# A scatter-add placed ahead of the inward sums in a four-layer graph network

## The chip, the cores and the metric

The kernel runs on one core of one Trainium2 chip. The metric is the device time of one execution in microseconds (us). The core has TensorE (PE, its weight loads PEld), VectorE (DVE), ScalarE (ACT), GpSimd (POOL) and SyncE (SP); SyncE and ScalarE issue plain DMAs, GpSimd the indirect ones (gathers and scatters), and 16 DMA engines carry them all.

## The reference

A graph of 6250 nodes with 128 features and 106250 edges, sorted by target `dst`, passes through four layers; each adds its result to x and begins with a layer norm and a relu.

- Layer 0, attention: `e = leaky_relu(s_src[src] + s_trg[dst])`, a softmax of e over the edges of each target, and the sum of `h[src]` weighted by it.
- Layer 1, gated: `a_in = mean over edges into a node of feat_in[src]`, `a_out = mean over edges out of a node of feat_out[dst]`, then a GRU cell. Both means are taken on h and multiplied by the weights afterwards.
- Layer 2, relations: means by target and edge type (7 types), times a weight matrix of each type.
- Layer 3, attention with edge features, four heads.

The change concerns layers 0 and 1. `a_out` is the sum against the sort order: rows of h go to `src`, which is random.

## The kernel before

Edges lie in 831 tiles of 128, nodes in 50 blocks of 128. A step is one pair of tile and block; there are 880 (the list of steps holds 49 tiles that straddle two blocks, and padding). `self.blk` and `self.til` hold block and tile of each step and are loaded into registers, eight at a time. Stages follow one another with a barrier between (`end_phase`). In a stage every engine runs its own loop over the steps (`steps`), in turns of U = 16 with groups of B = 4; each part of such a loop has a lag in steps, so `(3, row)` does row for step n - 3. Engines wait for one another by semaphores (`hold`). The order on each engine is the order written; no planner is in it.

*Set-up* (`prepare`). SyncE loads the tile numbers, ScalarE the whole of x and waits for it, GpSimd gathers rows of indices (L293, and seven at L297), and VectorE makes the step lists and the per-step index columns `rel`, `srcf` (source of each edge of a step) and `typ`.

*Attention of layer 0* (`gat_edges`). GpSimd gathers a row of 136 numbers (128 features, 8 scores) for each edge of each of the 831 tiles, into a ring of 64 tiles (`gather_tiles`, L690), with at most eight in flight. TensorE adds in PSUM the target's score (L908) and, through the identity matrix, the gathered one (L910); VectorE masks them (L966), takes the running maximum by a chain of short instructions with TensorE (L832, L845), ScalarE makes the exponentials (L941), VectorE scales each step's row (L989), TensorE sums by target (L926), VectorE adds the sum to the block (L859).

*Inward sums* (`gather_sum("in_sum", kinds=True)`). GpSimd gathers 831 tiles of h (L690); VectorE makes the selection matrix (L752) and the one-hot of types (L1224); TensorE multiplies (L1183, L1189); VectorE adds (L1261). The selection matrices are stored to memory for layer 3 (L1167). Two side jobs run here: ScalarE zeroes eight tables `t_out` in 16 transfers of about 1.7 MB, spread over the stage (L1152); and VectorE counts for each edge the earlier edges of its step with the same source (L1235, into `self.ahead`), from `t_srcrow`, which SyncE loads as 220 transfers of 256 KB (L736).

*Averages* (`mean_in`). Divides by counts, and turns `ahead` into the scatter's row numbers `sidx`: the source where no earlier edge has it, a dump row elsewhere.

*Scatter* (`scatter_out`). Per step TensorE takes the rows of the target block (L1390), ScalarE copies them (L1371), TensorE joins edges of equal source (L1399), ScalarE copies the sums (L1380), and GpSimd adds them into table `t_out[r % 8]` by an indirect DMA with add (L1348), each waiting for the one eight before it. VectorE builds the two matrices (L745, L1413) and, after waiting for the scatter that used the same slot, copies four row numbers (L1422).

*Reading back* (`mean_out`). SyncE loads the eight tables in 16 halves of 1.7 MB (L1445) into a buffer, VectorE copies and adds them (L1458, L1461) and divides (L1466 to L1470).

Then come the products of layer 1, the GRU, layer 2, and layer 3, whose loop gathers with another helper, `gather_steps` (L718): one row per edge of every step, 880 gathers, indices from `srcf`, no limit of eight.

## Time and profile before

| what | us |
|---|---|
| median of 3 runs (7319.26 to 7326.31) | 7320.61 |
| the profiled execution | 7330.56 |
| its span, first to last instruction | 7328.8 |
| PE busy, share of the span | 4974.0 (68%) |
| DVE busy | 4006.0 (55%) |
| ACT busy | 1560.7 (21%) |
| POOL busy | 4765.4 (65%) |

A share of busy time is an average over stages that different engines limit. Times in the rows below count from the span's start. Where a row of the timeline has a bracket, the engine sat idle before it for so long, until the instruction behind the arrow.

### The profile page before, as it was taken

The page shows a single profiled execution, that of the slowest core. Times are in us where ns is not written, and L with a number is a line of the kernel's source. Part 1 is how long each engine was busy: PE and PEld are TensorE (multiplying, and loading weights), DVE is VectorE, ACT ScalarE, POOL GpSimd, SP SyncE. Part 2 cuts the span into 40 slices and gives each one's busy share as a digit, 9 for nine tenths or more (in the row PEclk, how much of TensorE's full clock was granted, in tenths as well). Part 3 has the DMA queues.
Part 4 walks back from the last instruction along what each step waited for, and adds up shares of the span by engine and source line. Part 5 has one row for each costly group of instructions (what it writes and reads, how often), then busy time and mean ns, then how long its engine had stood idle before and what let it go on. Part 6 is the DMA issues. An engine that isn't in the chain of part 4 may idle for free. (4 is left out here: it accounts for less than half of the span.)

```text
span 7328.8 us, 139448 instructions
## 1 busy us (share of the span) xinstructions
PE 4974.0 (68%) x23150; PEld 4489.2 (61%) x23151; DVE 4006.0 (55%) x12484; ACT 1560.7 (21%) x3946; POOL 4765.4 (65%) x4270
## 2 busy tenths in 40 slices
PE   3999999937777764555554534688777757777665
PEld 2988888837777764444444432347777756666564
DVE  7555555565555551111111116676666667888888
ACT  3000000010000002222222213430000006666664
POOL 0776666517777768888888870017777755777774
PEclk9999999965555556656666656885555559999998
DMA  2433333316666656666666664045565535666665
GB/s 64 102 93 86 86 86 87 81 54 185 179 187 187 188 159 108 109 107 108 109 107 108 109 97 129 6 164 159 155 158 155 158 108 168 195 198 198 193 194 151
DMA packets 791771, 966.43 MB, mean 132 GB/s; under 512 B 116384, under 2 KB 475168, under 8 KB 791616
## 3 DMA queue, kind: packets, MB, share of 16 engines
q1 hardware_dynamic: 502384, 645.86, 28.9%
q0 software_dynamic: 235136, 287.46, 23.2%
q10 hardware_dynamic: 54096, 31.69, 1.6%
q14 instruction: 136, 1.11, 0.0%
q8 instruction: 19, 0.31, 0.0%
HBM read 722.35 MB, written 242.20 MB: 132 GB/s over the span
## 5 line engine op out<-in xcount | busy, mean ns | idle before, releaser
L1348 POOL DMA_INDIRECT t_out<-two_sums,aux x880 | 1367.9, 1554 | 301.8 <-issue 170.8
L690 POOL DMA_INDIRECT aux<-t_rel,aux x831 | 835.4, 1005 | 787.5 <-DVE aux L1208 534.6
L690 POOL DMA_INDIRECT two_sums<-t_gat,two_sums x831 | 825.3, 993 | 583.2 <-DVE h_norm L989 246.1
L718 POOL DMA_INDIRECT two_sums<-t_sent,two_sums x880 | 906.4, 1030 | 364.4 <-issue 340.0
L1390 PE MATMUL so_pe<-h_norm,aux 128*128 x1760 | 569.9, 427 | 813.6 <-DVE aux L745 813.6
L690 POOL DMA_INDIRECT aux<-t_h,aux x831 | 821.1, 988 | 437.1 <-DVE aux L1208 176.9
L1390 PEld LDWEIGHTS so_pe<-h_norm,aux 128*128 128x128 f32 x1760 | 468.4, 322 | 870.9 <-issue 870.9
L1183 PE MATMUL in_sum_p<-aux 128*128 x1760 | 687.2, 494 | 362.9 <-POOLq L689 318.7
L1183 PE MATMUL rel_sum_p<-aux 128*128 x1760 | 685.5, 494 | 132.6 <-POOLq L689 110.8
L1422 DVE COPY aux<-scatter_rows 128x4 int32 (+1 forms) x220 | 40.4, 184 | 1296.0 <-DMA t_out<-two_sums,aux 1296.0
L926 PE MATMUL ge_po<-h_norm 128*128 128x136 f32 x1760 | 703.8, 505 | 57.6 <-DVE h_norm L989 55.0
L1183 PEld LDWEIGHTS in_sum_p<-aux 128*128 128x128 f32 x1760 | 465.0, 325 | 390.9 <-issue 388.5
L1198 PEld LDWEIGHTS rel_sum_p<-inverse_counts,two_sums 128*128 128x128 f32 x1760 | 470.9, 328 | 164.1 <-issue 163.9
L1183 PEld LDWEIGHTS rel_sum_p<-aux 128*128 128x128 f32 x1760 | 468.5, 326 | 152.1 <-issue 148.6
L1399 PE MATMUL so_pc<-two_sums 128*128 128x136 f32 x1760 | 560.4, 421 | 1.2 <-ACT two_sums L1380 1.2
L926 PEld LDWEIGHTS ge_po<-h_norm 128*128 128x128 f32 x1760 | 469.7, 328 | 86.4 <-issue 39.8
L1815 PE MATMUL ae_po<-two_sums 128*128 128x132 f32 x1760 | 404.6, 316 | 169.7 <-DVE acc L859 162.6
L910 PE MATMUL ge_pe<-two_sums,ident 128*128 x1760 | 505.7, 361 | 1.3 <-POOLq L689 1.3
L908 PEld LDWEIGHTS ge_pe<-target_scores,two_sums 128*128 128x128 f32 x1760 | 492.0, 335 | 17.9 <-issue 17.5
L1261 DVE TENSOR_TENSOR acc<-acc,in_sum_p 128x135 f32 x880 | 256.9, 292 | 439.4 <-PE in_sum_p L1189 434.6
L1380 ACT ACTIVATE two_sums<-so_pc 128x136 f32<-128x136 f32 x880 | 248.2, 282 | 1160.4 <-PE so_pc L1399 1085.2
L1198 PE MATMUL rel_sum_p<-inverse_counts,two_sums 128*128 x1760 | 414.6, 310 | 104.9 <-DVE two_sums L745 90.2
(289 smaller groups left out, 10526.4 us busy)
## 6 DMA issues: line engine op xcount, KB each, us to landing
two_sums<-t_relrow SPq DMA_DIRECT2D x440, 256.0 KB
two_sums<-t_srcrow SPq DMA_DIRECT2D x220, 256.0 KB
t_sel<-aux SPq DMA_DIRECT2D x220, 256.0 KB
aux<-t_relrow SPq DMA_DIRECT2D x220, 256.0 KB
aux<-t_srcrow SPq DMA_DIRECT2D x220, 256.0 KB
t_selT<-two_sums SPq DMA_DIRECT2D x220, 256.0 KB
two_sums<-t_selT SPq DMA_DIRECT2D x220, 256.0 KB
two_sums<-in_edge_t SPq DMA_DIRECT2D x880, 64.0 KB
```

What stands on the lines that cost most here:

```text
L690: nc.gpsimd.indirect_dma_start(rows[:, r % R, :], None, table, bass.IndirectOffsetOnAxis(idx[:, r:r + 1], 0))\
L718: self.nc.gpsimd.indirect_dma_start(rows[:, at.k % R, :], None, table, bass.IndirectOffsetOnAxis(idx[:, at.k:at.k + 1], 0))\
L908: nc.tensor.matmul(e, self.matrix(selT, at.k), self.strg[:, bass.ds(b, 1), :], start=True, stop=False)
L910: nc.tensor.matmul(e, self.ident[:], rows[:, bass.ds(t % R, 1), D:D + H], start=False, stop=True)\
L926: nc.tensor.matmul(psO[at.k % 4][:, 0:D + H], self.matrix(sel, at.k), vals[:, at.k, :], start=True, stop=True).then_inc(q["summed"], 1)
L1183: m = nc.tensor.matmul(o[:, 0:D], self.matrix(sel, at.k), rows[:, bass.ds(t % R, 1), :].rearrange("p o d -> p (o d)"), start=True, stop=True)
L1198: nc.tensor.matmul(psW[k // B][:, (k % B) * 8:(k % B + 1) * 8], self.matrix(selT, k), self.inv[:, bass.ds(b, 1), :], start=True, stop=True ...
L1261: v.tensor_tensor(a, a, psO[at.k % len(psO)][:, 0:width], ALU.add).then_inc(q["added"], 1)
L1348: nc.gpsimd.indirect_dma_start(self.t_out[r % TABLES], bass.IndirectOffsetOnAxis(idx[:, r:r + 1], 0), sums[:, r, :], None, compute_op=ALU. ...
L1390: nc.tensor.matmul(psE[k // B][:, (k % B) * D:(k % B + 1) * D], self.matrix(selT, k), self.hn[:, bass.ds(b, 1), :], start=True, stop=True) ...
L1399: nc.tensor.matmul(psC[at.k % 4][:, 0:136], self.matrix(same, at.k), vals[:, at.k, :], start=True, stop=True).then_inc(q["joined"], 1)
L1815: nc.tensor.matmul(psO[at.k // 2 % 2][:, j:j + D + H], self.matrix(sel, at.k), z[:, at.k, :], start=True, stop=True).then_inc(q["summed"], 1)
```

## The change

1. The zeroing of the tables moves from the inward sums into the set-up, on ScalarE's queue behind the load of x, all 16 transfers without a wait between them. The source of zeros and its semaphore live through the whole program.
2. Layer 0 gathers by `gather_steps`: a row for every step, 880 instead of 831. The gathered scores are added by VectorE, eight steps at once, no longer by TensorE; the mask is a second addition; scaling is done in place for four steps at once; the lags change, the loop is written in units of 64.
3. The scatter stage stands ahead of the inward sums. It counts the equal sources itself, out of the matrix `same`, and makes the row numbers in three instructions per four steps. GpSimd waits for the zeroing before the first scatter.
4. `mean_out` goes. In each of the 55 turns of the inward sums SyncE loads one block of each of the eight tables, and VectorE sums the eight, divides and writes the block's average (`outward`); the last five turns do blocks 0 to 4 again.
5. The inward sums lose the counting and the loads of `t_srcrow`; `mean_in` loses the row numbers.

```diff
+        self.nought = self.sb("nought", [P, 136])
+        self.zeroed = self.nc.alloc_semaphore("tables_zeroed")
...
+                act.wait_ge(blanked, 1)
+                for k, a, b in self.pieces_zeroed():
+                    act.dma_start(self.t_out[k].rearrange("(b p) d -> p b d", p=P)[:, a:b, :],
+                                  self.nought[:].rearrange("p (o d) -> p o d", o=1).broadcast_to([P, b - a, 136]))\
+                        .then_inc(self.zeroed, 16)
...
+                v.memset(self.nought[:], 0.0).then_inc(blanked, 1)
...
-        Q, R = U, 64
-        q = {k: self.sem(f"ge_{k}") for k in ("idx", "selT", "target", "logit", "leaky", "exped", "cc", "scaled",
-                                              "sel", "summed", "added", "ready", "order", "passed")}
+        Q, R = U, STEPS_IDX
...
-                self.gather_tiles(pool, self.t_gat, rows, R, idx, q["idx"], q["scaled"], gathered, q["order"])
+                self.gather_steps(pool, self.t_gat, rows, idx, q["idx"], q["summed"], gathered, q["issued"])
...
-                def target(at, b, t):
-                    j, k = at.k // 8, at.k % 8
+                def target(at, b):
+                    j, k = at.k // 8 % 2, at.k % 8
                     hold(pe, q["selT"], at.n + 1)
                     if k == 0:
-                        hold(pe, q["logit"], at.turn * 2 + j - 1)
-                    e = psE[j][:, k * H:(k + 1) * H]
-                    nc.tensor.matmul(e, self.matrix(selT, at.k), self.strg[:, bass.ds(b, 1), :], start=True, stop=False)
-                    pe.wait_ge(q["order"], (t & TOP) + 1)
-                    nc.tensor.matmul(e, self.ident[:], rows[:, bass.ds(t % R, 1), D:D + H], start=False, stop=True)\
-                        .then_inc(q["target"], 1)
+                        hold(pe, q["logit"], at.uses(8) - 1)
+                    nc.tensor.matmul(psE[j][:, k * H:(k + 1) * H], self.matrix(selT, at.k),
+                                     self.strg[:, bass.ds(b, 1), :], start=True, stop=True).then_inc(q["target"], 1)
...
+                        hold(pe, q["scaled"], at.n + B)
...
+                    if at.k % 8 < 7:
+                        return
+                    half, k = at.k % Q // 8, at.k - 7
+                    hold(dve, q["target"], at.n + 1)
+                    for g in range(2):
+                        hold(dve, gathered[k // B + g], at.uses(R) * 64 + 64)
+                    if half == 0:
+                        hold(dve, q["exped"], self.batch(at, Q))
+                    now = lg[:, half * 8:half * 8 + 8, :]
+                    v.tensor_tensor(now, psE[at.k // 8 % 2][:, 0:8 * H].rearrange("p (s h) -> p s h", h=H),
+                                    rows[:, k:k + 8, D:D + H], ALU.add).then_inc(q["logit"], 1)
+                    hold(dve, q["logit"], at.uses(8) + 1)
+                    v.tensor_tensor(now, now, self.spread(off[:, bass.ds(at.n - 7, 8)], H), ALU.add)\
+                        .then_inc(q["masked"], 1)
...
-                def scale(at, t):
-                    if at.k % B == 0:
-                        hold(dve, q["exped"], at.uses(B) + 1)
-                    v.tensor_tensor(vals[:, at.k, 0:D].rearrange("p (h f) -> p h f", h=H),
-                                    rows[:, bass.ds(t % R, 1), 0:D].rearrange("p o (h f) -> p (o h) f", h=H),
-                                    vals[:, at.k, D:D + H].rearrange("p (h o) -> p h o", o=1).broadcast_to([P, H, F]),
-                                    ALU.mult).then_inc(q["scaled"], 1)
+                def scale(at):
+                    if at.k % B < B - 1:
+                        return
+                    k = at.k - B + 1
+                    hold(dve, q["exped"], self.batch(at, Q) + 1)
+                    vals = rows[:, k:k + B, 0:D].rearrange("p s (h f) -> p s h f", h=H)
+                    v.tensor_tensor(vals, vals, rows[:, k:k + B, D:D + H].rearrange("p s (h o) -> p s h o", o=1)
+                                    .broadcast_to([P, B, H, F]), ALU.mult).then_inc(q["scaled"], B)
...
-                self.steps(dve, [(0, front), (1, logit), (3, row), (4, low), (17, select), (21, scale, self.til),
-                                 (24, add, self.blk)], begin=(IDX - 2 * U) // U)
+                self.steps(dve, [(0, front), (1, logit), (3, row), (4, low), (18, select), (19, scale),
+                                 (27, add, self.blk)], unit=R)
...
-            if kinds:
-                @block.scalar
-                def _(act):
-                    act.wait_ge(q["cleared"], 1)
-
-
-                    pieces = [(k, a, b) for k in range(TABLES)
-                              for a, b in ((0, s.nb // 2), (s.nb // 2, s.nb + 1))]
-                    for n, (k, a, b) in enumerate(pieces):
-                        if n:
-                            act.wait_ge(q["summed"], n * s.steps // (len(pieces) + 1))
-                        act.dma_start(self.t_out[k].rearrange("(b p) d -> p b d", p=P)[:, a:b, :],
-                                      nought[:].rearrange("p (o d) -> p o d", o=1)
-                                      .broadcast_to([P, b - a, 136])).then_inc(zeroed, 16)
-                    act.wait_ge(zeroed, 16 * len(pieces))
...
+                    elif at.k == 0:
+                        for i in range(each):
+                            n = at.turn * each + i
+                            hold(sp, q["table_part"], n)
+                            for k in range(TABLES):
+                                sp.dma_start(tables[:, k, :], self.t_out[k].rearrange("(b p) d -> b p d", p=P)
+                                             [bass.ds(n % s.nb, 1), :, :].rearrange("o p d -> p (o d)"))\
+                                    .then_inc(q["table_in"], 16)
...
-                self.steps(sp, [(0, numbers), (4, store)])
+                self.steps(sp, [(0, numbers), (4, store)] if means else [(4, store), (0, numbers)])
...
-                    if kinds:
-                        if at.k % B == 0:
-                            hold(dve, landed[at.k // B], at.turn * 16 + 16)
-                        hold(dve, q["ahead"], at.n + 1 - B)
-                        col = bass.ds(at.n, 1)
-                        v.scalar_tensor_tensor(same[:, at.k % B, :], self.matrix(row, at.k), self.srcf[:, col],
-                                               lower[:], ALU.is_equal, ALU.mult, accum_out=self.ahead[:, col])\
-                            .then_inc(q["ahead"], 1)
...
+                def outward(at):
+
+                    if at.k:
+                        return
+                    for i in range(each):
+                        n = at.turn * each + i
+                        one = bass.ds(n % s.nb, 1)
+                        hold(dve, q["table_in"], (n + 1) * 16 * TABLES)
+                        hold(dve, q["table_done"], n)
+                        v.tensor_reduce(whole[:], tables[:].rearrange("p k d -> p d k"), AX.X, ALU.add)\
+                            .then_inc(q["table_part"], 1)
+                        hold(dve, q["table_part"], n + 1)
+                        v.tensor_scalar(self.gout[:, one], whole[:, 135:136], 1.0, None, ALU.min).then_inc(q["table_sum"], 1)
+                        v.tensor_scalar(few[:, 0:1], whole[:, 135:136], 1.0, None, ALU.max).then_inc(q["table_sum"], 1)
+                        hold(dve, q["table_sum"], 2 * n + 2)
+                        v.reciprocal(few[:, 1:2], few[:, 0:1]).then_inc(q["table_count"], 1)
+                        hold(dve, q["table_count"], n + 1)
+                        v.tensor_scalar(self.aux2[:, one, 0:D].rearrange("p o d -> p (o d)"), whole[:, 0:D], few[:, 1:2],
+                                        None, ALU.mult).then_inc(q["table_done"], 1)
...
+                    self.steps(dve, [(0, front), (B, add, self.blk), (12, outward)], begin=begin)
...
-                do(v.tensor_scalar(dump[:], self.pidx[:], float(nb * P), None, ALU.add))
-                do(v.tensor_scalar(f[:, 0:s.steps], self.ahead[:, 0:s.steps], 0.0, None, ALU.is_equal))
-                do(v.tensor_scalar(t[:, 0:s.steps], self.srcf[:, 0:s.steps], dump[:, 0:1], None, ALU.subtract))
-                do(v.tensor_tensor(t[:, 0:s.steps], t[:, 0:s.steps], f[:, 0:s.steps], ALU.mult))
-                do(v.tensor_scalar(t[:, 0:s.steps], t[:, 0:s.steps], dump[:, 0:1], None, ALU.add))
-                do(v.tensor_copy(self.sidx[:, 0:s.steps], t[:, 0:s.steps]))
...
+    def pieces_zeroed(self):
+
+        half = self.s.nb // 2
+        return [(k, a, b) for k in range(TABLES) for a, b in ((0, half), (half, self.s.nb + 1))]
...
+                pool.wait_ge(self.zeroed, 16 * len(self.pieces_zeroed()))
...
+                    if at.k % B == 0:
+                        hold(dve, q["same"], at.n + B)
+                    hold(dve, q["ahead"], at.n + 1 - B)
+                    v.scalar_tensor_tensor(earlier[:, at.k % B, :], self.matrix(same, at.k), 1.0, lower[:], ALU.mult,
+                                           ALU.mult, accum_out=ahead[:, at.k:at.k + 1]).then_inc(q["ahead"], 1)
...
-                    hold(dve, scattered[at.k], at.turn * 16, go if at.k % B == B - 1 else None)
+
+                    hold(dve, scattered[at.k], at.turn * 16)
                     if at.k % B == B - 1:
-                        k = at.k - at.k % B
-                        v.tensor_copy(idx[:, k:k + B], self.sidx[:, bass.ds(at.n - B + 1, B)]).then_inc(q["idx"], B)
+                        k, cols = at.k - at.k % B, bass.ds(at.n - B + 1, B)
+                        hold(dve, q["ahead"], at.n + 1)
+                        v.tensor_scalar(first[:], ahead[:, k:k + B], 0.0, None, ALU.is_equal).then_inc(q["first"], B)
+                        hold(dve, q["first"], at.n + 1)
+                        v.scalar_tensor_tensor(place[:], self.srcf[:, cols], dump[:, 0:1], first[:], ALU.subtract,
+                                               ALU.mult).then_inc(q["row"], B)
+                        hold(dve, q["row"], at.n + 1)
+                        v.tensor_scalar(idx[:, k:k + B], place[:], dump[:, 0:1], None, ALU.add).then_inc(q["idx"], B)
...
-    def mean_out(self):
-
-        nc, s = self.nc, self.s
-        nb = s.nb
-        half = nb // 2
...
+            self.scatter_out()
+            self.end_phase()
             self.gather_sum("in_sum", self.t_h, self.src, kinds=True)
             self.end_phase()
             self.mean_in()
-            self.end_phase()
-            self.scatter_out()
-            self.end_phase()
-            self.mean_out()
...
```

## Rows read from the trace of the kernel before

**Rows 1.** The head of the page of the kernel before: span, instructions.

```profile
span 7328.8 us, 139448 instructions
```

**Rows 2.** Single lines: times, ns min/median/max, first and last start in us.

```profile
L690 POOL DMA_INDIRECT two_sums<-t_gat,two_sums x831: 938/944/1468, 176.6 to 1441.4; - x167
...
L690 POOL DMA_INDIRECT aux<-t_h,aux x831: 940/944/7742, 1619.3 to 2699.7; - x167
...
L1348 POOL DMA_INDIRECT t_out<-two_sums,aux x880: 1553/1553/1822, 2734.3 to 4368.7; - x176
...
L718 POOL DMA_INDIRECT two_sums<-t_sent,two_sums x880: 940/944/1473, 6089.5 to 7262.9; - x176
```

**Rows 3.** The timeline, us: start, duration; last addition of the attention loop.

```profile
1534.28 0.30 DVE L859 TENSOR_TENSOR acc<-acc,ge_po 128x136 f32 x1 [0.57 <-DVE acc L859]
```

**Rows 4.** Groups of instructions, 400 to 1200 us: busy us, mean ns | idle before.

```profile
L690 POOL DMA_INDIRECT two_sums<-t_gat,two_sums x507 | 504.7, 995 | 295.7 <-DVE h_norm L989 184.3 <-issue 104.6 <-DMA two_sums<-t_gat,two_sums 5.8
L926 PE MATMUL ge_po<-h_norm 128*128 128x136 f32 x1049 | 422.8, 507 | 32.6 <-DVE h_norm L989 31.3
...
L989 DVE TENSOR_TENSOR h_norm<-two_sums,h_norm 128x128 f32<-128x128 f32 x523 | 150.3, 287 | 127.5 <-issue 125.6
```

**Rows 5.** The timeline of TensorE in the attention loop.

```profile
1009.71 0.80 PE L926 MATMUL ge_po<-h_norm 128*128 128x136 f32 x2
...
1010.59 0.58 PE L910 MATMUL ge_pe<-two_sums,ident 128*128 x2
1011.02 0.80 PE L926 MATMUL ge_po<-h_norm 128*128 128x136 f32 x2
```

**Rows 6.** Groups of instructions in the inward sums, 1700 to 2700 us.

```profile
L690 POOL DMA_INDIRECT aux<-t_h,aux x774 | 758.3, 980 | 243.1 <-issue 145.8 <-DMA aux<-t_h,aux 56.1 <-PE in_sum_p L1189 41.1
...
L1235 DVE SCALAR_TENSOR_TENSOR two_sums<-two_sums,src_f 128x128 f32<-128x128 f32 x820 | 284.8, 347 | 0.0
```

**Rows 7.** The timeline in the scatter stage.

```profile
3509.76 1.55 POOL L1348 DMA_INDIRECT t_out<-two_sums,aux  x1 [0.30 <-DMA t_out<-two_sums,aux]
3509.79 0.17 DVE L1422 COPY aux<-scatter_rows 128x4 int32 x1 [5.58 <-DMA t_out<-two_sums,aux]
...
3510.39 0.68 DVE L1413 TENSOR_TENSOR two_sums<-aux,src_f 128x512 f32<-128x512 f32 x1
```

**Rows 8.** The timeline from the tables' loads to the next stage.

```profile
4378.09 88.00 SPq L1445 DMA_DIRECT2D two_sums<-t_out  x16
...
4486.31 0.35 SPq L612 DMA_DIRECT2D a<-in_W_in_t  x1
```

**Rows 9.** Groups of instructions in layer 3, 6200 to 7200 us.

```profile
L718 POOL DMA_INDIRECT two_sums<-t_sent,two_sums x747 | 772.2, 1034 | 227.8 <-issue 205.9 <-DVE two_sums L1847 21.9
...
L1904 DVE TENSOR_TENSOR two_sums<-two_sums 128x512 f32<-128x512 f32 x187 | 128.1, 685 | 0.0
```

**Rows 10.** Busy us (and count) of PE, PEld, DVE, ACT, POOL, clock, DMA, GB/s.

```profile
400.00:800.00 400.00, 365.92 (x1626) 356.08 (x1625) 223.76 (x787) 20.05 (x80) 257.11 (x259) 1.00 0.36 88
```

**Rows 11.** DMA queues of the page: packets, MB, share of 16 engines.

```profile
q10 hardware_dynamic: 54096, 31.69, 1.6%
```

**Rows 12.** The line that loads the tables: ns min/median/max of its issue.

```profile
L1445 SPq DMA_DIRECT2D two_sums<-t_out x16: 359/360/3687, 4378.1 to 4465.7; - x16
```

**Rows 13.** DMA queues from 1757 to 1763.5 us, during one zeroing.

```profile
q10 hardware_dynamic: 2753, 1.50, 90.4%
...
q0 software_dynamic: 71, 0.13, 6.8%
```

**Rows 14.** The timeline of the set-up: VectorE's conversion, next stage's first instruction.

```profile
36.01 1.46 DVE L395 TENSOR_SCALAR acc<-acc,h_norm 128x128 f32<-128x128 int32 x7 [1.67 <-DMA acc<-in_tile_rows,h_norm]
...
48.12 1.28 ACT L447 ACT_TABLE_LOAD   x1 [47.31 <-PEq L164]
```

**Rows 15.** The timeline in layer 3: a gather beside VectorE's scaling.

```profile
6630.84 0.68 DVE L1904 TENSOR_TENSOR two_sums<-two_sums 128x512 f32<-128x512 f32 x1
6630.89 1.45 POOL L718 DMA_INDIRECT two_sums<-t_sent,two_sums  x1 [0.30 <-issue]
```

165 lines of the change are left out of this document (59 added, 106 removed).

## The prediction, made before the changed kernel was run

> **What bounds the kernel now.** I read the stretches first, then first and last start of each stage's gathers, then what ends the idle time inside a stage. Nearly all of the 7328.8 us [rows 1] lies in four loops over 830 to 880 steps. In the attention loop of layer 0 GpSimd issues 831 gathers from 176.6 to 1441.4, 1.52 us each, though one takes 0.944 by the median; the last addition of the loop is at 1534.3 [rows 2, 3]. In 800 us of it GpSimd is idle 295.7 us, 184.3 of them behind VectorE's scaling (L989), and TensorE does 1049/2 = 524.5 steps, 1.525 us each [rows 4]. TensorE's own step, undisturbed, is 1.31 us (1009.71 to 1011.02), 0.43 of it the pair of L910 that adds the gathered scores [rows 5]. So here the consumers bound, not the gathers. In the inward sums it is the other way round: 831 gathers from 1619.3 to 2699.7 are 1.30 us each [rows 2], and a gather there is 0.980 busy plus about 0.30 of issue with TensorE waiting for it [rows 6]. The scatters run from 2734.3 to 4368.7, 1.859 us apiece, 1.553 plus 0.30, never longer by the median [rows 2, 7]. Then 4378.09 to 4486.31 is only the reading back and averaging of the eight tables [rows 8].
>
> **The change part by part.** All terms are against the profiled execution, 7330.6 us around a span of 7328.8; the median of the runs shown is 7320.6, 10 lower.
>
> *Reading back, removed from its own stage.* The stretch from the first load to the first instruction of the next stage goes: 4486.3 - 4378.1 = -108 us, one barrier in it [rows 8]. In its place stand, per 16 steps of the inward sums (about 20 us), eight loads on SyncE and five short VectorE instructions, the longest over 8 x 136 elements; an instruction over 512 elements takes 0.69 us [rows 9], so some 1.4 us for that one and 2.5 for the five. What hides them is VectorE's gap: it loses 16 x 0.347 = 5.6 us in the same 16 steps [rows 6]. SyncE queues the loads twelve steps before VectorE wants them. Uncovered, 55 x 2.5 = 138 us would come back.
>
> *Six instructions of the averaging stage* over 880 columns go. Between the last gather at 2699.7 and the first scatter at 2734.3 [rows 2] lie 35 us, with landing, averages over 6400 columns and the scatters' fill; the six are a small part. Ends 0 and -10, I take -4.
>
> *Inward sums.* GpSimd bounds them before and after, so losing VectorE work and 220 loads of 256 KB gives only what they take from a gather: 980 ns on the mean against 944 by the median [rows 2, 6]. With 970 and 0.30: 830 x 1.273 = 1057, plus the 7 us of the one long first gather (7742 ns), against 1080 now: about -16; the zeroing that now stops the other queues for a while goes too, but the tables' loads come. I take -12. Ends: -45 (all gathers at 0.944) and +20 (one more microsecond lost in a third of the 55 turns).
>
> *Attention loop.* Removed: L910's pair on TensorE and the step-by-step scaling on VectorE with its second list of register loads; added: 49 gathers (880 for 831). TensorE: 1.31 - 0.43 = 0.88 us a step, near 1.0 with the running maximum. VectorE: busy 223.76 us in 400 us, that is 0.854 a step over 262 steps [rows 10]; sixteen scalings of 0.287 become four of 0.685, the length of the same operation on 512 elements in layer 3 (L1904) [rows 4, 9]: 0.854 - 0.116 + 0.03 for two additions of the mask = 0.77. Both are under GpSimd's step, so the gathers become the bound, as in layer 3, where exactly this helper runs at 880 gathers from 6089.5 to 7262.9, 1.335 us each, with VectorE busier than here [rows 2, 9]. A gather there is 1.034 busy on the mean, in the inward sums 0.980. I take 1.015 + 0.303 = 1.318, as this loop has three large VectorE instructions per four steps (two selections and the scaling), between the one and the four of those loops: 880 x 1.318 = 1160. The tail after the last gather shrinks from 93 us (1441.4 to 1534.6), a backlog of 64 tiles, to landing, one running maximum and some 16 steps of 0.5 to 0.9: 22. So 176.6 + 1160 + 22 = 1359 for 1535: -176. Ends: 0.944 a gather and a tail of 15, -246; 1.034 and 35, -146.
>
> *Zeroing the tables, moved into the set-up.* 16 transfers on ScalarE's queue, 28.4 MB of that queue's 31.69, which took 1.6% of 16 engines for 7328.8 us, 117 us of all sixteen [rows 11]. Now they lie 60 us apart in a loop of 1080 us; then they stand back to back behind the load of x. The zeroing alone is 117 x 28.4 / 31.69 = 105 us, 6.6 apiece. Two things make it show. First the issue: of two loads of 1.7 MB in a row the second held its issuer for 3.687 us (median 0.360) [rows 12], so 16 take ScalarE 15 x 3.7 to 15 x 6.6 us, 55 to 98, after x's load; and ScalarE must reach the barrier that ends the set-up, at 48 us now [rows 14]. Second the starving: in 6.5 us of one zeroing its queue had 90.4% of the engines and moved 1.50 MB, the gathers' queue 0.13 MB, 20 GB/s [rows 13]. The set-up needs 8 gathers of rows, 1.4 MB; at 20 GB/s they take 70 us, unless the zeroing is over, at about 12 (x, at the same rate) + 105 = 117. VectorE takes up the last of them at 36.01 now, and the next stage begins 12 us later [rows 14]. Both roads lead to an end of the set-up near 105 for 48: +58. Ends: +15 and +100 (all of it behind the zeroing).
>
> The Trainium skill, DMA: Bandwidth & Descriptors, section Issuing engines are not separate DMA queues, says that transfers of all issuers run on the same 16 engines and interleave; sharing of that kind would make the set-up's own transfers last about twice as long, +20 us. The row of the zeroing shows 90.4% against 6.8%, so I go by the row and keep the fair split as a rival.
>
> *Scatter, now ahead of the inward sums.* Per step VectorE gets the count of earlier equal rows (0.347) and per four steps three short instructions in place of one copy; in all some 3.5 us per 7.4 (0.69 and 0.5 for the selections, 4 x 0.35 and the reading of its sum, the short ones), in the gap that it now spends waiting. Behind its wait for a scatter stand only the later steps' own work, at least 10 steps ahead of GpSimd. The fill before the first scatter grows by some 2 us. Every scatter took 1553 ns, also beside L1413, which reads SBUF twice [rows 2, 7], but gathers beside such instructions do not: one of 1.45 us began just after L1904 had started [rows 15]. VectorE is released by a scatter's landing, so its phase stays; I take 8 us for stray meetings, +10 in all, ends 0 and +60.
>
> Sum: -108 - 4 - 12 - 176 + 58 + 10 = -232. 7330.6 - 232 = 7098.6, less the 10: **7089 us**, ratio 0.968.
>
> **The rivals.**
> *A, the zeroing is hidden after all.* Its queue gives the gathers their share and ScalarE issues at the median of 0.360 us each. For: the set-up has little else to carry, and 15 of the 16 loads of tables did not hold their issuer. Against: those came one at a time, 16 in 88 us [rows 8, 12]. Set-up +15: 7046.
>
> *B, the attention loop stays bound by its consumers.* For: between the two engines runs a chain per 16 steps (maximum, turn, spread, exponential), and TensorE's idle is not all explained by L910. Against: layer 3 has the same chain with more VectorE work at 1.335. At 1.43 a step, 880 x 1.43 + 30 = 1288 instead of 1182: 7195.
>
> *C, slower than before.* VectorE's counting instruction reads SBUF twice, is released by scatters landing at nearly the phase at which GpSimd starts the next one (3509.76 beside 3509.79) [rows 7], and each scatter waits for it. With the whole 0.347 per scatter and nothing of my 10: 880 x 0.347 = 305, 7384. It decides from (232 + 10)/880 = 0.275 us a scatter. Against: in the inward sums 820 of the same form ran beside gathers of 0.980 on the mean [rows 6], which leaves at most 36 ns each. The Trainium skill, SBUF - State Buffer, section SBUF: two separate sides, calls the shared pair an exclusive lock for the whole instruction, against a VectorE instruction with two SBUF inputs too; by it this rival would have its full price. The long gather of [rows 15] agrees with it; no scatter here shows it.
>
> **How the numbers follow.** Forecast 0.62; A 0.20; B 0.13; C 0.04; 0.01 for no change by sums of bounds. The range 7010 to 7180 reaches past A on one side and into B on the other; it leaves out most of B, C, and a set-up at +100 together with the slow end of the loops. A measurement of this kernel tells 0.2% (15 us) from no change: faster 0.95, within 0.2% 0.01, slower 0.04.
>
> **What would show it.** Right: the stage after the attention loop begins near 1415 (1535 + 58 - 176); gathers of that loop 1.30 to 1.34 apart with GpSimd idle only 0.30 before each; no L910 pair; the set-up ends between 90 and 120 with ScalarE held in its transfers; scatters still 1.553; inward sums 1.27 to 1.29 a gather; nothing between the averaging of the inward sums and the products. Wrong: a set-up that ends near 60 (A), GpSimd in the attention loop waiting for the totals (B), scatters over 1.6 (C), or VectorE in the inward sums waiting for the tables' loads.

## The result, and the profile of the changed kernel

The changed kernel takes **7076.0 us** by the median of three runs (7067.4 to 7077.4), the kernel before 7320.6 (7319.3 to 7326.3): a ratio of 0.966, 95% interval 0.9639 to 0.9683. The profiled spans are 7075.6 and 7328.8 [rows 1], so the trace has to account for -253.2 us. Of the experiments below one execution is left out of its kernel's number as a slow one, 7604.3 us in experiment 5, whose other three lie between 7387.5 and 7391.2.

First the single lines of the changed kernel, as in [rows 2]: ns min/median/max of one, then first and last start in us.

```profile
L725 POOL DMA_INDIRECT two_sums<-t_gat,two_sums x880: 938/944/1438, 239.8 to 1379.2; - x176
...
L1359 POOL DMA_INDIRECT t_out<-two_sums,aux x880: 1553/1553/1939, 1504.2 to 3145.3; - x176
...
L697 POOL DMA_INDIRECT aux<-t_h,aux x831: 940/944/1432, 3155.4 to 4207.4; - x167
```

Then its timeline at the joints: start, duration, engine, line.

```profile
3.00 109.16 ACTq L287 DMA_DIRECT2D t_out<-nought  x16
...
42.47 1.46 DVE L402 TENSOR_SCALAR acc<-acc,h_norm 128x128 f32<-128x128 int32 x7 [5.90 <-DMA acc<-in_tile_rows,h_norm]
...
113.19 1.28 ACT L454 ACT_TABLE_LOAD   x1 [112.38 <-PEq L164]
...
1408.40 0.30 DVE L866 TENSOR_TENSOR acc<-acc,ge_po 128x136 f32 x1 [0.21 <-DVE acc L866]
...
4215.82 0.34 DVE L1302 TENSOR_SCALAR inverse_counts<-acc 128x350 f32<-128x350 f32 x1 [1.15 <-PEq L164]
...
4228.01 0.35 SPq L619 DMA_DIRECT2D a<-in_W_in_t  x1
```

These starts, against the same places of before, give the whole difference:

| stretch | before, us | after, us | difference |
|---|---|---|---|
| start to the first gather of the attention loop | 176.6 | 239.8 | +63.2 |
| attention loop, first gather to last addition | 1357.7 | 1168.6 | -189.1 |
| last addition to the next stage's first gather or scatter | 85.0 | 95.8 | +10.8 |
| scatters, first one to the first start of what follows | 1643.8 | 1651.2 | +7.4 |
| reading back and averaging the tables | 108.2 | - | -108.2 |
| inward sums, first gather to the end of the averages | 1115.0 | 1072.6 | -42.4 |
| the rest | 2842.5 | 2847.6 | +5.1 |

The set-up now ends at 113.19, where it ended at 48.12 [rows 14]: that is the +63.2, and it is paid to one row, 109.16 us in which ScalarE issues sixteen transfers. The long first gather of the inward sums (7742 ns at most in [rows 2]) is 1432 at most now. The scatter's fill has moved from one of the joints to another: +10.8 in one, and part of the -42.4, since the averages after the inward sums last 12.2 us (4215.8 to 4228.0) where 26.1 stood with the fill behind them, from this row of before to the first scatter at 2734.3:

```profile
2708.18 0.34 DVE L1294 TENSOR_SCALAR inverse_counts<-acc 128x350 f32<-128x350 f32 x1 [1.12 <-PEq L164]
```

The seven gathers of the set-up, from the DMA views of the set-up (the last number is the median of us from issue to landing), before and after:

```profile
acc<-in_tile_rows,h_norm POOLq DMA_INDIRECT x7, 3.0
acc<-in_tile_rows,h_norm POOLq DMA_INDIRECT x7, 6.2
```

All 880 scatters as one group, before and after. The median is 1553 ns in both, the mean is not the same:

```profile
L1348 POOL DMA_INDIRECT t_out<-two_sums,aux x880 | 1367.9, 1554 | 301.8 <-issue 170.8 <-DMA t_out<-two_sums,aux 75.3 <-DMA aux<-t_relrow 33.7
L1359 POOL DMA_INDIRECT t_out<-two_sums,aux x880 | 1374.7, 1562 | 392.0 <-issue 187.8 <-ACT two_sums L1392 133.5 <-DMA t_out<-two_sums,aux 68.3
```

The busy time grew by 6.8 us, nearly the whole +7.4 of the stage: of 429 scatters between 1600 and 2400 us 39 are longer than 1.57 us, of 431 between 2800 and 3600 us of before none is.

The groups of the attention loop, 400 to 1200 us, answer to [rows 4]: busy us, mean ns of one, idle time before them and what ended it.

```profile
L725 POOL DMA_INDIRECT two_sums<-t_gat,two_sums x616 | 613.0, 995 | 187.7 <-issue 130.1 <-PE ge_po L929 57.6
L929 PE MATMUL ge_po<-two_sums,h_norm 128*128 128x136 f32 x1228 | 489.5, 503 | 19.5 <-DVE acc L866 19.4
...
L913 PE MATMUL ge_pe<-target_scores,two_sums 128*128 x1228 | 280.3, 303 | 93.1 <-DVE two_sums L752 69.4 <-DVE two_sums L971 23.7
```

GpSimd's idle time is 187.7 us over 616 gathers, 0.305 each, where it was 0.58. A part of it still ends with a sum of TensorE's (57.6 us), but 0.305 is also what stands before a gather in layer 3 of before [rows 9], so those waits cost nothing that shows. TensorE, at 1228/2 = 614 steps in 800 us, now stands idle for 112.6 us ahead of these two products. Over the whole loop a gather is 991 ns and the gathers stand 1139.4/879 = 1.296 us apart.

The inward sums, 3200 to 4200 us, answer to [rows 6].

```profile
L697 POOL DMA_INDIRECT aux<-t_h,aux x791 | 760.9, 962 | 241.1 <-DMA aux<-t_h,aux 134.7 <-issue 70.4 <-PE in_sum_p L1194 35.6
...
L1239 DVE TENSOR_REDUCE two_sums<-two_sums 128x136 f32<-128x1088 f32 x52 | 109.4, 2104 | 0.0
```

A gather fell from 980 to 962 ns, and the sum over eight tables takes 2.10 us.

### The profile page after: what moved, and what is told of

Same layout as the page of the kernel before. It is cut to its first block and busy times, and to the rows that moved or that the text cites. A ratio compares the mean times of both kernels' runs of the same rounds, so it can differ in the third digit from the quotient of the medians.

```text
span 7075.6 us, 130400 instructions
## 1 busy us (share of the span) xinstructions
PE 4652.5 (66%) x21390; PEld 4135.5 (58%) x21391; DVE 4207.4 (59%) x12626; ACT 1509.2 (21%) x3781; POOL 4798.9 (68%) x4319
## 5 line engine op out<-in xcount | busy, mean ns | idle before, releaser
L1359 POOL DMA_INDIRECT t_out<-two_sums,aux x880 | 1374.7, 1562 | 392.0 <-issue 187.8
L725 POOL DMA_INDIRECT two_sums<-t_gat,two_sums x880 | 872.5, 991 | 470.3 <-DVE two_sums L949 202.4
L697 POOL DMA_INDIRECT aux<-t_h,aux x831 | 799.9, 963 | 261.6 <-DMA aux<-t_h,aux 138.1
L929 PE MATMUL ge_po<-two_sums,h_norm 128*128 128x136 f32 x1760 | 697.2, 502 | 31.8 <-DVE acc L866 31.6
L1435 DVE SCALAR_TENSOR_TENSOR two_sums<-two_sums,aux 128x128 f32<-128x128 f32 x880 | 239.3, 292 | 763.2 <-DMA t_out<-two_sums,aux 736.6
L1188 PEld LDWEIGHTS in_sum_p<-aux 128*128 128x128 f32 x1760 | 461.7, 323 | 319.4 <-issue 314.9
L929 PEld LDWEIGHTS ge_po<-two_sums,h_norm 128*128 128x128 f32 x1760 | 472.8, 329 | 40.4 <-DVE acc L866 38.6
L913 PE MATMUL ge_pe<-target_scores,two_sums 128*128 x1760 | 401.3, 304 | 141.6 <-DVE two_sums L752 114.9
L1194 PEld LDWEIGHTS in_sum_p<-aux 128*128 128x128 f32 x1760 | 481.4, 334 | 0.0
```

What stands on the lines that cost most here:

```text
L697: nc.gpsimd.indirect_dma_start(rows[:, r % R, :], None, table, bass.IndirectOffsetOnAxis(idx[:, r:r + 1], 0))\
L725: self.nc.gpsimd.indirect_dma_start(rows[:, at.k % R, :], None, table, bass.IndirectOffsetOnAxis(idx[:, at.k:at.k + 1], 0))\
L913: nc.tensor.matmul(psE[j][:, k * H:(k + 1) * H], self.matrix(selT, at.k), self.strg[:, bass.ds(b, 1), :], start=True, stop=True).then_inc( ...
L929: nc.tensor.matmul(psO[at.k % 4][:, 0:D + H], self.matrix(sel, at.k), rows[:, at.k, :], start=True, stop=True).then_inc(q["summed"], 1)
L1188: m = nc.tensor.matmul(o[:, 0:D], self.matrix(sel, at.k), rows[:, bass.ds(t % R, 1), :].rearrange("p o d -> p (o d)"), start=True, stop=True)
L1194: m = nc.tensor.matmul(o[:, D:D + R_], self.matrix(sel, at.k), self.matrix(hot, at.k, 8)[:, 0:R_], start=True, stop=True)
```

## The experiments

They ask four things: what holds the set-up, what freed the attention loop, what the inward sums lost, and whether a version beats both kernels. The kernel before was run again beside each of them, with medians between 7320 and 7331 us; the ratios go by those.

**1. The zeroing out of the set-up and into the attention loop.**

```diff
             def _(act):  # set-up
-                for k, a, b in self.pieces_zeroed():
-                    act.dma_start(self.t_out[k]...[:, a:b, :], self.nought...).then_inc(self.zeroed, 16)
...
                 def weights(at):  # attention loop, once in 16 steps
+                    for k in range(TABLES):
+                        act.dma_start(self.t_out[k]...[:, block b, :], self.nought[:]).then_inc(self.zeroed, 16)
```

> The changed kernel, with the sixteen large transfers that zero the eight tables taken out of the set-up; instead ScalarE issues eight small ones (one block of each table) in every batch of sixteen steps of the attention loop, and the scatter waits for the last of them. Theory (the issue of the large transfers holds ScalarE's queue to 112 us, and the set-up's end stands behind it): the next stage begins at 48 to 54 us instead of 113, the attention loop keeps its 1.296 us a step since TensorE and GpSimd don't touch ScalarE's queue, and the whole is near 7076 - 60 = 7015 us. Rival (the zeroing writes some 28 MB, and they cost wherever they stand, because they take the DMA engines from the gathers): the loop's gathers spread out from 1.296 to 1.33 or more, and 30 to 60 us of the gain come back: 7045 to 7075. Second rival (the eight issues delay ScalarE's exponentials and so the scaling and the sums): GpSimd waits for a gather buffer once in 16 steps, by the tail of eight issues of up to 1 us: +8 us x 55 batches at worst, over 7300.

Measured 7016.7 us, ratio to the kernel before 0.958 (0.9563 to 0.9595), span 7012.8. Its timeline where the set-up ends and at the last addition of the attention loop,

```profile
49.04 1.28 ACT L449 ACT_TABLE_LOAD   x1 [48.24 <-PEq L164]
...
1344.39 0.29 DVE L861 TENSOR_TENSOR acc<-acc,ge_po 128x136 f32 x1 [0.21 <-DVE acc L861]
```

and the gathers of that loop, as a single line:

```profile
L720 POOL DMA_INDIRECT two_sums<-t_gat,two_sums x880: 938/944/1470, 175.6 to 1315.2; - x176
```

The set-up ends at 49.0, and the loop's gathers stand 1139.6/879 = 1.2965 us apart, as before the move, and from first gather to last addition it takes 1168.8 us for 1168.6. The zeros, 28 MB and more (here 55 blocks of each table for 51), cost 64 us in the set-up and nothing in the attention loop. Both rivals fall: the gathers don't spread, and ScalarE's eight issues (about 4 us in 21) are not in anyone's way. The scatters alone took longer, 1652.4 us from first to last for 1641.1; in the two later versions with the zeroing in the loop they took 1655.2 and 1651.9, in all other versions of the changed kernel 1641.1 to 1648.3. Why is open.

**2. The kernel before, with its zeroing given to ScalarE in the set-up.** The same lines as the minus lines above, added to the set-up of the kernel before, and its zeroing in the inward sums taken out.

> The kernel before, with nothing changed but the place of the tables' zeroing: taken from the inward sums and given to ScalarE in the set-up, as in the changed kernel. Theory (issue hold alone): the set-up ends 65 us later (near 113 us), and the inward sums lose whatever the zeroing cost them, up to 12 us if it was the cause of the 28.5 us that this stage lost between the two kernels, so +37 to +60 in all (7358 to 7381 us). If the zeroing was the whole cause of the 28.5 us, the inward stage, first gather to the first instruction of the next stage, falls from 1088.9 to near 1060; if the scatter's place ahead of it (with the reading back that it brings) was, it stays at 1085 to 1089.

Measured 7384.7 us, 4 over what was expected, ratio 1.008 (1.0063 to 1.0097); in the profiled runs +43.0, inside it. Its single lines:

```profile
L700 POOL DMA_INDIRECT two_sums<-t_gat,two_sums x831: 938/944/1433, 239.3 to 1504.2; - x167
...
L700 POOL DMA_INDIRECT aux<-t_h,aux x831: 940/944/7593, 1681.8 to 2749.6; - x167
```

The first gather comes 62.7 us later (239.3 for 176.6), and the inward sums take 1067.8 us between first and last gather instead of 1080.4: 12.6 us were the zeroing's own price there. (Between first and last gather this stage takes 1048.6 to 1052.9 us in the eight programs that have it as in the changed kernel, so a difference of 12 is clear of chance.) A further 7.0 us were lost by layer 3's loop, which nobody edited (1166.4 for 1173.4): 62.7, -12.6 and -7.0 make the +43. The gather of 7.6 us is still there without any zeroing beside it, so the zeroing was not its cause. What is remains open.

**3. Eight transfers for sixteen; 4. longer pieces.** Experiment 3 zeroes a whole table with each transfer; experiment 4 writes pieces of 2720 bytes for 544.

```diff
-        return [(k, a, b) for k in range(TABLES) for a, b in ((0, half), (half, self.s.nb + 1))]
+        return [(k, 0, self.s.nb + 1) for k in range(TABLES)]
```

```diff
-        self.nought = self.sb("nought", [P, 136])
+        self.nought = self.sb("nought", [P, 5 * 136])
...
-                    act.dma_start(self.t_out[k].rearrange("(b p) d -> p b d", p=P)[:, a:b, :],
+                    act.dma_start(self.t_out[k][a * P:b * P, :].rearrange("(p c b) d -> p c (b d)", p=P, b=5),
...
```

> The changed kernel with the same zeroing of the tables in eight transfers of a whole table each instead of sixteen of half a table, still by ScalarE in the set-up. The trace of the changed kernel shows the DMA engines full from 7 to 124 us. Theory by bytes (the issue waits for room in a queue that the engines empty at their own rate): ScalarE's issues take 12 to 13 us each, and the set-up ends at 108 to 116 us as before. Theory by count (each transfer costs its issuer some 6 us whatever its size): the issues end near 53 us and the set-up near 60, so -50 us.

> The changed kernel, with the zeros written in pieces of 2720 bytes instead of 544 (a wider tile of zeros, the table's rows dealt out to partitions five at a time; the tables are 8% longer for it), still sixteen transfers of ScalarE in the set-up. Theory by packets (each of the 54 thousand packets costs the DMA engines a fixed part of its time, and this is why the queue drains at only 285 GB/s): the zeroing ends at 75 to 95 us instead of 124, and the set-up 30 to 50 us earlier, 7025 to 7045 us. Rival by bytes (the engines or the memory are at their rate): 8% more bytes, the set-up ends 5 to 10 us later.

Experiment 3 took 7072.9 us in its one run, experiment 4 7052.5, ratio 0.963 (0.9616 to 0.9648). First the DMA view of the changed kernel, 0 to 130 us (busy tenths in 40 slices, then the queue of the zeroing with packets, MB and share of 16 engines), then ScalarE's timeline in experiment 3, then in experiment 4.

```profile
DMA  2999999999999999999999999999999999999800
...
q10 hardware_dynamic: 54096, 31.69, 100.7%
```

Experiment 3:

```profile
3.00 102.70 ACTq L287 DMA_DIRECT2D t_out<-nought  x8
106.72 1.28 ACT L454 ACT_TABLE_LOAD   x1 [105.92 <-PEq L164]
```

Experiment 4:

```profile
3.57 83.09 ACTq L287 DMA_DIRECT2D t_out<-nought  x16
87.89 1.28 ACT L454 ACT_TABLE_LOAD   x1 [87.09 <-PEq L164]
```

Half as many transfers of twice the size hold ScalarE 102.7 us instead of 109.2: 12.8 us each instead of 6.8. So it is not a price per transfer. The DMA engines are full from 3 to 120 us; the issue waits until they have taken what was issued before. With 8% more bytes in pieces five times as long the hold is 83.1 us. What the core moves in GB/s, 10 to 110 us in 40 slices, in the changed kernel and then in experiment 4:

```profile
GB/s 342 293 290 284 300 284 285 284 293 335 338 345 339 284 284 307 325 317 284 285 284 284 285 285 284 284 284 285 284 285 284 283 285 285 284 284 284 285 285 284
GB/s 339 290 335 395 395 392 394 393 391 404 413 411 409 393 395 391 392 390 392 387 387 383 387 393 384 392 386 382 385 379 382 376 375 330 358 384 320 4 0 0
```

In the middle it is some 390 GB/s instead of some 285. So the way the zeros are cut up matters; the edit also changes which rows a partition writes, and no run separates that from the length of the pieces. The set-up ends 25.3 us earlier where 30 to 50 were expected, and the whole is 7 us over the expected range.

**5. The attention loop of before in the changed kernel.** `gat_edges` and what it calls are those of the kernel before, nothing else.

> The changed kernel with the attention loop of the kernel before (one gather and one picking of marks for each pair of products, scaling step by step), all else as changed. Theory (the parts add up; the loop's gain is its own and doesn't hang on the scatter's place): the loop takes 1358 us again instead of 1169, and the whole is 7076 + 189 = 7265 us, 7255 to 7275. Rival (some of the gain is lent by the stage's neighbours, by the transfers of the zeroing that still run when it starts or by buffers): the difference is below 175 or above 205 us.

Measured 7390.4 us, ratio 1.008 (1.0062 to 1.0103): 125 us over what was expected, and slower than the kernel before. The stages tell which part misses. The loop took 1359.0 us, first gather (239.5) to last addition (1598.5), 190.4 more than in the changed kernel: that is the theory, to a microsecond or two. But the attention loop of layer 3, whose code is the changed kernel's, took 1282.4 us for 1166.6. The single line of this run's gathers in that loop, and then the group (6100 to 7100 us) of VectorE's conversion that opens a turn of the loop:

```profile
L725 POOL DMA_INDIRECT two_sums<-t_sent,two_sums x880: 939/947/1460, 6035.2 to 7317.6; - x176
```

and

```profile
L713 DVE CAST two_sums<-src_f x42 | 8.0, 190 | 155.0 <-issue 155.0
```

VectorE stood idle 155.0 us ahead of this one line, 21 times, behind no semaphore. Once in about 48 us the timeline shows it, with GpSimd's gathers stopped 6 to 7 us behind it:

```profile
6693.64 0.17 DVE L713 CAST two_sums<-src_f  x1 [7.78 <-issue]
...
6699.08 1.41 POOL L725 DMA_INDIRECT two_sums<-t_sent,two_sums  x1 [6.10 <-DVE two_sums L1825]
```

**6. The same with thirteen small VectorE instructions more in the set-up.**

```diff
-                v.memset(self.nought[:], 0.0).then_inc(blanked, 1)
+                for r in range(13):
+                    v.memset(self.nought[:, 8 * r:8 * r + 8], 0.0).then_inc(blanked, 1)
+                v.memset(self.nought[:, 104:136], 0.0).then_inc(blanked, 1)
```

> The changed kernel with the attention loop of before once more, but with thirteen small VectorE instructions more in the set-up, which change nothing but where the rest of VectorE's program lies. In the run without them the second layer's loop, whose code is the changed kernel's own, took 116 us more than in any other kernel: VectorE waited 7.4 us for nothing that the trace shows at each of its loop's turns, against 0.4 us. Theory (it is the place of the loop's code in VectorE's program, and chance): the waits are gone or of another size, and the whole is near 7265 us, 7255 to 7280. Rival (it comes from what the old attention loop leaves behind, or from the loop itself): 7385 to 7395 us again.

Measured 7253.6 us, ratio 0.990 (0.9887 to 0.9920). The same two views, the gathers' line and the conversion's group:

```profile
L727 POOL DMA_INDIRECT two_sums<-t_sent,two_sums x880: 940/944/1468, 6025.8 to 7186.4; - x176
```

and

```profile
L715 DVE CAST two_sums<-src_f x47 | 10.7, 227 | 8.9 <-issue 8.8
```

The idle time is 8.9 us for 155.0, the layer-3 loop 1160.6 us for 1282.4. Thirteen instructions that run once, 6 ms earlier, took 137 us off, 122 of them in this loop. All that the edit seems to leave for that loop is another place of its code in VectorE's program; that the fetching of that code at a loop's turn is what stalls is a reading that fits, but no row names it. Of the attention loop, the two runs together say that its gain is its own: from first gather to last addition it took 1359.0 and 1356.7 us, 190 and 188 more than in the changed kernel.

**7. A third product back on TensorE.**

```diff
+                    nc.tensor.matmul(psE[j][:, 256 + k * H:256 + (k + 1) * H], self.ident[:], self.strg[:, bass.ds(b, 1), :],
+                                     start=True, stop=True)
                     nc.tensor.matmul(psE[j][:, k * H:(k + 1) * H], self.matrix(selT, at.k),
                                      self.strg[:, bass.ds(b, 1), :], start=True, stop=True).then_inc(q["target"], 1)
```

> The changed kernel with a third TensorE matmul a step back in the attention loop: a second picking product beside the first, written to columns that nobody reads, so that TensorE has about its load of the kernel before (three matmuls a step for two), while the gathers, the marks and the scalings stay as changed. Theory (the stage before was bound by TensorE's chain of products, and it is the product taken away that set the pace free): the loop goes from 1.296 to 1.40 us a step or more, +100 to +150 us, 7175 to 7230. Rival (the loop is now GpSimd's with room under it, and the gain came from VectorE's marks and waits): 0 to +15 us.

Measured 7217.7 us, ratio 0.986 (0.9839 to 0.9872). Its last addition, and its stretch 400 to 800 us (busy us and count of PE, PEld, DVE, ACT, POOL, then clock, DMA share, GB/s), with that of the changed kernel behind it. The last addition:

```profile
1556.94 0.30 DVE L866 TENSOR_TENSOR acc<-acc,ge_po 128x136 f32 x1 [0.21 <-DVE acc L866]
```

then its stretch,

```profile
400.00:800.00 400.00, 374.16 (x1669) 364.40 (x1670) 220.04 (x641) 9.98 (x34) 284.32 (x293) 0.50 0.39 96
```

and that of the changed kernel:

```profile
400.00:800.00 400.00, 302.56 (x1279) 284.49 (x1279) 247.04 (x728) 11.16 (x38) 306.45 (x308) 0.50 0.43 104
```

TensorE is busy 374.2 of 400 us, and the loop takes 1316.7 us (240.2 to 1556.9), 148 more than in the changed kernel. So one pair of products, put back on TensorE with all else as changed, brings back 148 of the 189 us that the loop lost. The other 41 no run assigns.

**8. Scaling one step at a time.** `scale` works on one step's 136 columns, sixteen times in sixteen steps.

> The changed kernel with VectorE scaling the gathered rows one step at a time, as the kernel before did, sixteen instructions for four in sixteen steps. Theory (the loop is GpSimd's now, with VectorE busy some 60% of it, so VectorE's extra 100 us or so in the loop are hidden): the loop stays at 1.290 to 1.305 us a step, -5 to +8 us in all. Rival (a quarter of VectorE's work with two operands in SBUF on top means more gathers met and made longer, and its turns come later): 1.33 us a step or more, +30 to +60 us.

Measured 7074.5 us, ratio 0.966 (0.9644 to 0.9676): no change. Its gathers as a single line, as the group of 400 to 1200 us, and its last addition in the timeline:

```profile
L725 POOL DMA_INDIRECT two_sums<-t_gat,two_sums x880: 938/944/1447, 240.2 to 1359.6; - x176
...
L725 POOL DMA_INDIRECT two_sums<-t_gat,two_sums x630 | 609.5, 967 | 192.0 <-issue 143.2 <-PE ge_po L929 48.8
```

and

```profile
1406.25 0.30 DVE L866 TENSOR_TENSOR acc<-acc,ge_po 128x136 f32 x1 [0.21 <-DVE acc L866]
```

The total is as the theory has it, the inside is not. The gathers are faster, 1.2735 us apart against 1.296 (967 ns each for 995), not slower, though VectorE spends more time in instructions with two operands in SBUF, 175.1 us of scaling for 105.8 in the 800; and the last addition comes 1166.1 us after the first gather, against 1168.6. The 20 us were given back between the last gather and the last addition, 46.6 us for 29. So the loop has two bounds almost on top of each other: GpSimd at 1139 us plus its tail, the consumers at some 1166. Why shorter instructions of VectorE's leave the gathers shorter, no run shows.

**9. Marks made with one operand in SBUF (on top of experiment 1).**

```diff
-            self.nc.vector.tensor_tensor(sel[...four steps...], self.four(self.iota[:]),
-                                         self.spread(self.rel[:, bass.ds(at.n, B)], P), ALU.is_equal).then_inc(made, B)
+            for r in range(B):
+                self.nc.vector.tensor_scalar(self.matrix(sel, at.k + r), self.iota[:], self.rel[:, bass.ds(at.n + r, 1)],
+                                             None, ALU.is_equal).then_inc(made, 1)
```

> The kernel with the zeroing in the attention loop (7017 us), and in it the marks of the targets (attention loop, inward sums) made by four comparisons of the row of numbers with one column's scalar, a step each, instead of one comparison of two SBUF operands for four steps. Theory (a gather gets longer when a VectorE instruction with two operands in SBUF runs beside it; a comparison with a scalar has one): gathers fall from a mean of 991 ns to 965 to 975 in the attention loop and from 963 to 945 to 955 in the inward sums, -20 to -35 us in all, 6982 to 6997 us. Rival (the extra instructions' fixed cost fills VectorE or brings its waits later, or the comparison with a scalar blocks as well): no gain, 7010 to 7060.

Measured 7061.6 us, ratio 0.964 (0.9627 to 0.9659), 45 us slower than experiment 1 and just over the range of its rival. Its gathers of the attention loop (400 to 1200 us) and of the inward sums (3300 to 4100 us), and the loop's last addition:

```profile
L720 POOL DMA_INDIRECT two_sums<-t_gat,two_sums x627 | 610.6, 974 | 191.1 <-issue 132.2 <-PE ge_po L923 58.3 <-DVE two_sums L708 0.6
```

the inward sums,

```profile
L692 POOL DMA_INDIRECT aux<-t_h,aux x640 | 606.8, 948 | 195.1 <-DMA aux<-t_h,aux 117.3 <-issue 56.7 <-PE in_sum_p L1192 20.7
```

and the last addition:

```profile
1353.27 0.30 DVE L860 TENSOR_TENSOR acc<-acc,ge_po 128x136 f32 x1 [0.56 <-DVE acc L860]
```

The gathers got faster by what the theory gave, 974 ns instead of 994 and 948 instead of 962. That doesn't show its reason: the edit takes away the second operand, but it also makes four short instructions of a long one, and in experiment 8 that alone, with the second operand kept, took 28 ns off a gather. No run separates the two. The saving reached the total in one stage of three: the inward sums took 1040.0 us between first and last gather instead of 1051.8, and nothing was given back behind them. In the attention loop the gathers ended 15 us earlier and the last addition came 8.9 us later than in experiment 1; VectorE's marks now take 4 x 0.301 us instead of 0.694, which is the likely reason. The sums of the means in layer 2 went further the same way: 21 us more between their gathers, and 32 us more behind them.

The Trainium skill, SBUF — State Buffer, section SBUF: two separate sides, has VectorE and GpSimd share a port pair that one of them holds for a whole instruction, among others when VectorE reads two operands from SBUF and GpSimd reads SBUF too. The gathers of this experiment (20 and 14 ns less with one such instruction fewer in four steps) and those of experiment 10 (18 ns more with one more a step) agree in direction, those of experiment 8 don't; the scatters show little of it, at a median of 1553 ns beside such instructions in every run and a mean of 1562 for 1554 since one more a step stands beside them.

**10. VectorE's counting back in the inward sums.** One instruction of the form of L1235 in [rows 6] per step, its result unused; it takes 0.287 us on the mean where L1235 took 0.347.

> The changed kernel with VectorE's counting instruction, one a step, put back in the inward sums (its result is not used; the kernel before had it there). Of the 28.5 us that this stage lost, 12.6 were the zeroing's by the run with the zeroing moved alone, and some 6 the long first gather; some 9 us are open. Theory (they are VectorE's counting, which meets the gathers): the stage goes from 1052.0 us between its first and last gather to 1058 to 1064. Rival (they are the averages of table rows which the kernel before stored in this stage, or chance of phase): it stays within 4 us of 1052.

**11. Without reading the tables back.** `outward` and the loads of the tables are left out, so the outward means are zeros.

> The changed kernel without the reading back and the averaging of the eight tables in the inward sums: neither the tables' transfers on SyncE's queue nor VectorE's reduction, reciprocal and scaling are there, so the outward means are left out of the computation (zeros stand in their place). Theory (the reading lies beside GpSimd's chain and costs what is left of it, nothing or almost): the inward sums stay at 1.2675 us a gather, 0 to -10 us, 7066 to 7076. Rival (what VectorE does for the averages, the reduction of 2.10 us above all, meets the gathers): -15 to -40 us.

Experiment 10 took 7062.6 us (ratio 0.965, 0.9633 to 0.9665), experiment 11 7060.3 (0.964, 0.9621 to 0.9653). The gathers of the inward sums, then those of the means' sums in layer 2, first of experiment 10 and then of 11:

```profile
L697 POOL DMA_INDIRECT aux<-t_h,aux x831: 940/944/1437, 3154.4 to 4221.5; - x167
L697 POOL DMA_INDIRECT aux<-t_rel,aux x831: 938/944/1465, 4660.9 to 5731.0; - x167
```

and of experiment 11:

```profile
L697 POOL DMA_INDIRECT aux<-t_h,aux x831: 940/945/1466, 3160.4 to 4219.8; - x167
L697 POOL DMA_INDIRECT aux<-t_rel,aux x831: 940/946/1462, 4658.2 to 5734.6; - x167
```

The counting costs the inward sums 15.1 us (1067.1 for 1052.0), 18 ns a gather, 3 us over what the theory gave. Yet the kernel is 13 us faster in all, as a loop that nobody edited took 1070.1 us instead of 1093.6. That loop took between 1070 and 1097 us in thirteen programs with the same code for it: this is the floor below which a total says nothing here and a stage must be compared with itself. It need not be chance alone: the three lowest, 1070.1, 1076.4 and 1081.3, are experiments 10, 11 and 12, the three that edit the inward sums and not this loop; the other ten lie between 1085.6 and 1097.4. Why is open. The same holds for experiment 11: 16 us faster in all, but the inward sums, the only stage edited, took 7.4 us more, not less, which is outside its expectation and stays unexplained. So no cost of the reading back can be seen, and its rival of 15 to 40 us is out. An edit of this stage can then move it by some 7 us for a reason that nothing shows, and the 12.6, 15.1 and 10 us that are read from it in experiments 2, 10 and 12 are no surer than that.

**12. One operand in SBUF in the inward sums alone (on top of experiment 1).** The edit of experiment 9, in that stage only.

> The kernel with the zeroing in the attention loop, and in it the comparisons with one operand in SBUF only in the inward sums, where the run with them in three stages took 1040.0 us between the first and the last gather instead of 1051.8 and nothing was given back behind it; the attention loop and the sums of the means keep the comparison of four steps, since there the time came back behind the last gather (24 and 32 us). Theory: the inward sums at 1038 to 1042 us, the other stages as in the kernel with the zeroing in the loop within some 8 us each, 6995 to 7010 us. Rival (the stages' chance differences from program to program are as large as this gain, so that the whole doesn't show it): 7005 to 7030 with the inward sums at 1040 all the same.

Measured **6997.7 us** as the median of five runs, ratio 0.9546 (0.9533 to 0.9559), where experiment 1 has 0.9579 (0.9563 to 0.9595): the best version found, 4.5% under the kernel before and 1.2% under the changed one by the two ratios. Its gathers of the inward sums:

```profile
L692 POOL DMA_INDIRECT aux<-t_h,aux x831: 941/947/1141, 3105.9 to 4147.7; - x167
```

The inward sums take 1041.8 us between first and last gather, 10 less than in experiment 1; the rest of the 20 us between the two spans lies in loops that have the same code, so only the 10 are the edit's.

## Why the prediction was right, and where it was not

The time came 13 us under the forecast (7076 for 7089), the forecast case happened and no rival did. The main steps had the right mechanism; one half of the step on the zeroing did not, and the inward sums were mis-sized. By its steps:

- **Reading back, -108.** The stage is gone from the trace, 108.2 us. Hiding it was right (experiment 11), though the sum over the tables takes 2.10 us, not the 1.4 that was estimated by its length; the gap of 5.6 us covered that too.
- **Attention loop, -176; measured -189.** The mechanism is as told: TensorE's pair set the pace (experiment 7), GpSimd took over. The size was off in one term and by a little in another: a gather of 0.991 us and not 1.015 makes the gathers span 1139 us and not 1160, a tail of 29 and not 22 takes 7 back. What the step did not see is how near the consumers stand behind: at some 1166 us for a loop of 1169 (experiment 8). Its busy times were good (TensorE 302.6 and VectorE 247.0 us for 308 gathers in 400 us, 0.98 and 0.80 a step, for near 1.0 and 0.77), but they don't make that bound: 1166/880 is 1.325 a step. It must lie in what the engines wait for from one another, which the step did not price. Rival B's price was not paid, but its mechanism is the next bound, and it ate 20 us of faster gathers there and 24 in experiment 9.
- **Zeroing in the set-up, +58; measured +65 to the set-up's end (113.2 for 48.1).** The road by ScalarE's hold was right and a little over its upper end of 98: 109.2 us for sixteen, 6.8 each. The other road, the starving, failed. Beside the zeroing VectorE could take up the last gathered rows at 42.47 instead of 36.01 [rows 14], 6 us later and not 70. The step read 90.4% against 6.8% in [rows 13] as what the queues were given; more likely it is only what they had asked for. By the medians of the DMA view those gathers landed 6.2 us after their issue, 3.0 before. The Trainium skill, DMA: Bandwidth & Descriptors, section Issuing engines are not separate DMA queues, has all queues interleave on the same engines, and the trace agrees: twice as long, not starved. That sharing by itself would have given rival A's short set-up, as the gathers ended in time; the hold of ScalarE is what kept it from coming. That the wrong road led to the same 105 as the right one is luck: the forecast would have been the same with the hold left out. That the hold is the engines' rate and no price per transfer, experiments 3 and 4 show.
- **Inward sums, -12; measured -28 between first and last gather.** The term was mis-sized twice over. The zeroing's price was waved through as balanced by the tables' loads, and was 12.6 us by itself (experiment 2), while the loads cost nothing visible (experiment 11). The counting was worth 15.1 (experiment 10). With 6 us for the long first gather that is 34, some 6 more than measured; experiment 11 has an unexplained 7.4 of the same kind in this stage.
- **Scatter, +10; measured +7.4.** The median is 1553 ns again, the mean 1562 for 1554, and these 8 ns a scatter are nearly all of it: the stray meetings for which the step took 8 us happen. Which of VectorE's instructions lengthens a scatter no run isolates. Rival C is out: VectorE's counting stands beside all 880 scatters, and they lost 8 ns each and not 347.
- **Six instructions of the averages, -4, and the fill, +2.** The two joints together went from 111.1 to 108.0 us: -3. The rest, which the sum leaves as it is, took 5.1 more.
- The 10 us between the profiled execution of before and its median did not come back in the kernel after (7077.4 profiled, 7076.0 median), as the sum had assumed. The total of the steps missed by 21 (-253 for -232), and 8 of that went unseen for this reason.
- Of its signs of being right two came out just beside what was named: 1.296 us between the attention loop's gathers for 1.30 to 1.34, and 1.2675 between those of the inward sums for 1.27 to 1.29. The 1415 of the first sign is 1417 by its own terms; the last addition came at 1408.4.

## What to carry to other kernels

A large transfer is not issued and forgotten: when a queue has more to carry than the engines empty, the engine that issues it stands, and so does the barrier behind it. Cut it small and put it into a long loop whose DMA engines have room, as experiment 1 did for 60 us; the busy share of a queue in a window doesn't say what it would leave to others.

When a bound is taken away, look how far the next one stands behind it before speeding up the new one: in experiments 8 and 9 the gathers of the attention loop got 20 to 28 ns faster and ended earlier, and the stage gained 2.5 us at most.

Compare stages, not totals, below a per cent. The right total can hide a wrong inside, and an edit in one stage can move an untouched loop by 20 us, or by 120. And an edit that changes two things at once (the operands of an instruction and its length, in experiment 9) shows its effect, not its reason.
